# Quantised linears: rounding, transposes and copies run one token tile further ahead

### What is the reference?

```python
def _L0_ffn_ref(x, weight, bias):
    w_q, w_scale = _quantize_per_channel(weight)     # amax / 127, round, clip
    x_q, x_scale = _quantize_per_token(x_flat)       # the same for each token
    out = jnp.matmul(x_q, w_q.T) * x_scale * w_scale.T
    return out + bias
...
x = x + _L0_ffn_ref(_layernorm(x), L0_ffn_weight, L0_ffn_bias)   # stage pb
...                                                              # two transformer layers
x = x + _L0_ffn_ref(_layernorm(x), L0_ffn_weight, L0_ffn_bias)   # stage pd
```

### What was edited?

Four orders are changed in `phase_ffnq`. ScalarE applies the norm to tile tt+4, rounds tile tt+3 and copies tile tt+2 in the turn of tile tt (before: tt+3, tt+2 and tt+1, with the copy ahead of the rounding). TensorE transposes tile tt+2 behind the matmuls of tile tt (before: tile tt+1 ahead of them). VectorE rounds tile tt+2 and takes the maximum of tile tt+3 before it finishes tile tt (before: tt+1 and tt+2). No buffer, instruction shape or wait is added or taken away.

```diff
@@ scalar
-                for tt in range(3):
+                for tt in range(4):
                     apply(tt)
-                round1(0)
-                round1(1)
+                    if tt:
+                        round1(tt - 1)
                 evict(0)
+                evict(1)
                 for tt in range(NTT):
                     if tt:
                         square(tt - 1)
+                    if tt + 4 < NTT:
+                        apply(tt + 4)
                     if tt + 3 < NTT:
-                        apply(tt + 3)
-                    if tt + 1 < NTT:
-                        evict(tt + 1)
+                        round1(tt + 3)
                     if tt + 2 < NTT:
-                        round1(tt + 2)
+                        evict(tt + 2)
@@ tensor
                 turn(0)
+                turn(1)
                 for tt in range(NTT):
-                    if tt + 1 < NTT:
-                        turn(tt + 1)
                     t.wait_ge(*sem["ev"].at(tt + 1))
...
                         m.then_inc(sem["mm"].h)
+                    if tt + 2 < NTT:
+                        turn(tt + 2)
@@ vector
                 amax(0)
                 amax(1)
                 round2(0)
+                amax(2)
+                round2(1)
                 for tt in range(NTT):
-                    if tt + 1 < NTT:
-                        round2(tt + 1)
                     if tt + 2 < NTT:
-                        amax(tt + 2)
+                        round2(tt + 2)
+                    if tt + 3 < NTT:
+                        amax(tt + 3)
                     post(tt)
```

### Where does the old version spend its time?

The page is one execution under the profiler, slowest core; times in us unless marked ns, Lnnn a source line. Parts: engine busy times, 40 slices in busy tenths (PEclk is TensorE's granted clock), DMA queues, the critical chain, the costliest instruction groups (busy, mean ns, idle before and its releaser), DMA issues. The chain is left out here.

```text
span 3239.4 us, 59745 instructions; the slowest of 8 cores (3205.7 to 3239.4 us)
## 1 busy us (share of the span) xinstructions
PE 2738.8 (85%) x24176; PEld 1438.5 (44%) x24176; DVE 838.4 (26%) x1783; ACT 1763.5 (54%) x1916; POOL 228.0 (7%) x175
## 2 busy tenths in 40 slices
PE   0799785659999997899999879999987899999756
PEld 0466542234444444454444444454444544444322
DVE  3333445551221220310101342122110401101245
ACT  4311144459999999552032159999998641031133
POOL 1100003100000000001001000000000001001031
PEclk9999887779999999999999989999999999999758
DMA  9900102132111101056766531111120247557521
GB/s 203 66 2 2 27 1 79 66 50 30 21 24 21 28 11 28 9 70 70 74 78 68 51 47 24 21 28 21 21 37 1 38 67 77 66 78 92 103 77 67
DMA packets 268460, 157.74 MB, mean 49 GB/s; under 512 B 212512, under 2 KB 249632, under 8 KB 268064
## 3 DMA queue, kind: packets, MB, share of 16 engines
q0 software_dynamic: 242864, 92.28, 27.1%
q1 hardware_dynamic: 25328, 61.63, 6.6%
HBM read 214.71 MB, written 18.88 MB: 72 GB/s over the span
## 5 line engine op out<-in xcount | busy, mean ns | idle before, releaser
L1333 ACT ACTIVATE XTMPF<-cpsS_l,cNEGC 128x1024 bf16<-128x1024 f32 x1024 | 1098.1, 1132 | 31.6 <-PE cpsS_l L1294 29.6
L1278 PE MATMUL cpsV_l<-cVB_l,XTMPF 128*128 128x65 bf16 x8192 | 428.3, 195 | 39.6 <-DVE BIG L1378 37.8
L1476 PE MATMUL dpsH_l<-XNFM,WBUF 128*128 128x512 bf16 x2048 | 442.7, 379 | 3.5 <-PEq L1071 3.5
L1278 PEld LDWEIGHTS cpsV_l<-cVB_l,XTMPF 128*128 128x128 bf16 x8192 | 306.3, 98 | 277.8 <-issue 277.8
L1236 PE MATMUL cpsp_l<-XNFM,WBUF 128*128 128x512 bf16 x1024 | 300.7, 386 | 15.9 <-DMA WBUF<-bwq 15.8
L1476 PEld LDWEIGHTS dpsH_l<-XNFM,WBUF 128*128 128x128 bf16 x2048 | 200.2, 98 | 244.7 <-issue 3.9
L1503 ACT ACTIVATE BIG<-dpsH_l,cB1C 128x512 bf16<-128x512 f32 x128 | 87.9, 689 | 367.3 <-PE dpsH_l L1476 367.3
L1536 DVE COPY SOFT<-dpsH_l 128x512 f32<-128x512 f32 x64 | 44.3, 692 | 833.4 <-PE dpsH_l L1489 828.1
L1293 PE MATMUL cpsS_l<-cQBA_l,cKBA_l 64*128 64x512 bf16 x512 | 194.8, 380 | 56.3 <-ACT XTMPF L1333 56.3
L1489 PE MATMUL dpsH_l<-BIG,WBUF 128*128 128x512 bf16 x1024 | 235.2, 383 | 4.3 <-ACT cHID_l L1503 4.1
L1489 PE MATMUL dpsH_l<-cHID_l,WBUF 128*128 128x512 bf16 x1024 | 235.7, 384 | 0.0
(11 more groups left out here) (267 smaller groups left out, 2996.1 us busy)
## 6 DMA issues: line engine op xcount, KB each, us to landing
WBUF<-bw POOLq DMA_DIRECT2D x64, 1024.0 KB, 11.5
X<-x SPq DMA_DIRECT2D x4, 2048.0 KB, 20.2
spill<-X SPq DMA_DIRECT2D x16, 512.0 KB, 2.6
cKBA_l<-cKAB_l SPq DMA_DIRECT2D x32, 256.0 KB, 3.4
XTMPF<-spill SPq DMA_DIRECT2D x16, 512.0 KB, 4.5
y<-X SPq DMA_DIRECT2D x16, 512.0 KB, 2.6
XNFM<-fw SPq DMA_DIRECT2D x4, 1024.0 KB, 17.6
BIG<-wqkv POOLq DMA_DIRECT2D x16, 256.0 KB, 28.1
```

The lines of the kernel that those rows point to most:

```text
L1278: m = t.matmul(psV[i // 4][:, (i % 4) * 65:(i % 4 + 1) * 65], ut(s)[:, i * 128:(i + 1) * 128], VB[h // 2 % 2][:, (h % 2) * 1040 + kb * 65: ...
L1333: sc.activation(out=ut(s), in_=psS[s % 2][:, :], func=AF.Exp, bias=CNEGC[:, c:c + 1], scale=0.125).then_inc(sem["exp"].h)
L1476: m = t.matmul(psH[k % 4][:, :], WBUF[:, o:o + 128], fm(c, half * 1024 + tg * 512, 512), start=(c == 0), stop=(c == NCH - 1))
```

### What were the times without the change?

| what | value |
|---|---|
| median of 3 runs | 3222.36 us (3219.26 to 3365.57) |
| profiled execution, its own time | 3241.03 us |
| its span, slowest core (core 7) | 3239.4 us |
| spans of the 8 cores | 3205.7 to 3239.4 us |
| busy share of the span, PE / DVE / ACT / POOL | 85% / 26% / 54% / 7% |
| stage pb, first to last matmul of L968 | 503.4 to 639.9 us |
| stage pd, first to last matmul of L968 | 3095.3 to 3233.8 us |
| first scaling (L1002) in pb / in pd | 508.55 us / 3100.51 us |
| idle time of PE that ended with a rounded tile, pb from 500 us on | 45.4 us in 14 waits |

### What did the forecast say?

With the wait off the path, the busier of VectorE and TensorE bounds at 6.5 us a tile; each quantised stage falls from 134 to 97.5 us, both give 72 us: 3222 - 72 = 3150 us, range 3128 to 3182.

### What happened to the run time?

Change in run time: -3.0%.

The changed kernel takes 3130.1 us (lowest 3128.7) where the kernel before took 3222.4: a gain of 92 us. The ratio of the runs compared is 0.970, with a 95% interval of 0.967 to 0.973. The first profile of the changed kernel fell on an execution in which all eight cores had a granted clock of only 0.86, and such executions are left out of every comparison of times; the rows here are of a second profile, which took 3133.8 us (span 3132.2 us, slowest core 5, clock 0.954).

What follows compares the result with a forecast made beforehand.

Steps and rivals of the forecast that it cites:

- The wait leaves the path and the busier engine bounds: Both quantised stages: waits for the rounded tile, 47.7 us in the last and 45.4 in the other, leave the path.
- VectorE needs 6.0 us a tile, because GpSimd's overlap becomes common: Both quantised stages: VectorE needs about 4.7 us a tile, estimated at 6.0 with drains and adds stretched by GpSimd.
- The clock will be mostly, not always, at the upper level, so take 6.5 us: Both quantised stages: TensorE needs 5.0 us a tile at clock 0.90, near 7.4 at the lower level; 6.5 taken.
- The two stages take 134 us each before and give 72 us: First to last scaling, 15 tiles: 134 us becomes 97.5, a gain of 36 us per quantised stage, 72 in both.
- With the gaps gone the clock rises: TensorE in the quantised stages: granted clock, 0.61 for half the stage, was expected mostly at the upper level.
- The change puts the transposes a tile ahead: Both quantised stages: rounding and transposes go a tile ahead, so TensorE finds its next tile copied; idle was 3.03 us.
- The longer start stays hidden: Start of each quantised stage: the first scaling waits for the bias and GpSimd, so the longer start costs nothing.
- The way to the other side: Both quantised stages: 7.8 us a tile, only 34 us gained, 3188 us; chance of within 2% 0.38, slower 0.02.

### Why was the prediction right in direction and too small in size?

The main cause of the gain is a dependence ring through the program order of VectorE, which the change cuts. Before, VectorE rounded tile tt+2 only behind the scaling and the add of tile tt, which wait for the matmuls of tile tt; TensorE stood idle until that rounding was done. With VectorE's order alone put back the kernel took 3245.0 us, 0.7% more than before: nothing of the gain of 92 us is left without it. With VectorE's new order alone the last stage had 53 of its 56 us (slowest core of each profile).

- **The wait leaves the path and the busier engine bounds.** Right. VectorE was busy 53% of the two stages before (145 of 276 us) and about 90% after, and in the steady state of the last stage it waited for nobody, at 5.00 us a tile. With GpSimd's addition cut to 8 of 1024 columns, which shortens VectorE's operations and nothing of TensorE's, the kernel fell to 3109.3 us.
- **VectorE needs 6.0 us a tile, because GpSimd's overlap becomes common.** This is the term that was mis-sized. In stage pb it held: VectorE's add took 1.90 us on average and a tile 6.0 us in the steady state. In the last stage it did not: GpSimd's addition fell beside the maximum and the scalings, VectorE's add stayed at 1.30 us on average, and a tile took 5.0 us. The reason is read from the program and the trace, and no run changed it alone: ScalarE sets GpSimd free after the norm; in pb a square, which has to wait for VectorE's add, stands ahead of that norm. GpSimd's addition starts 0.3 us behind the scaling of a tile there and runs into the add, while in the last stage it starts 1.65 us ahead of the scaling and is over before the add. The forecast took the danger from one stretched add (2.46 against 1.23 us) and applied it to both stages.
- **The clock will be mostly, not always, at the upper level, so take 6.5 us.** The margin of 0.5 us for TensorE's clock wasn't needed. TensorE's 16 matmuls and 8 transposes take about 4.2 us at the upper level and 4.7 to 4.9 us at a granted clock near 0.8, both below VectorE's 5.0. So 15 tiles took 86.8 and 77.5 us (86.9 and 79.8 by the medians of the cores) instead of 97.5 each.
- **The two stages take 134 us each before and give 72 us.** The 134 us are the last stage of the slowest core of one profile, at a low granted clock; the medians of the eight cores are 131.2 and 126.2 us. So the starting point was 11 us too long and the forecast for after 28 us too long, and the two errors in part cancel: 91 us gained instead of 72. That is why 3150 us was predicted and 3130 us measured, near the lower end of the range of 3128 to 3182 us; without the first error the forecast would have been near 3160 us.
- **With the gaps gone the clock rises.** Right: it was 0.91 and 0.96 in the two stages after, and 0.76 and 0.75 before. It now has a size too. With TensorE kept busy in the gaps by matmuls that nobody reads, and the ring untouched, the clock rose to 0.96 and 0.98 and the kernel took 3189.8 and 3194.5 us, about 30 of the 92 us. So the clock alone is about a third of the gain, or somewhat more, since GpSimd's addition fell on more of VectorE's adds in that run.
- **The change puts the transposes a tile ahead.** Wrong as a description. TensorE's instruction sequence is the same in both kernels; only VectorE and ScalarE issue in another order.
- **The longer start stays hidden.** Right: the first scaling came 14.8 us behind the first normalisation in both stages, before the change 17.2 us in pb and 14.2 us in the last stage, as it waits for GpSimd's first addition (3.7 us of idle time in each after the change).
- **The way to the other side** (the clock stays at 1.2 GHz, 7.8 us a tile) did not come about. The forecast did not see a second ring, which was nearer: in pb VectorE's new order with ScalarE's old one gives 138.1 us where it was 131.8, since the square of a finished tile then stands ahead of the rounding that VectorE waits for. The change moves ScalarE's rounding a tile ahead as well, and that keeps the ring open.

### What carries over to other kernels?

Where engines that run in order hand tiles round a ring, write out each engine's instruction sequence and ask which operation of the next tile stands behind one that waits for this tile's result; a low busy share on every engine at once was the sign here (TensorE 66%, VectorE 53%). Move that operation ahead on every engine of the ring, for one engine moved alone may close another ring. Then price the bound that is left from the duration of its operations one by one, and look at what runs beside each of them, since a reordering decides that too. Take the length of a stage from all cores, not from the slowest one alone.

### What did the runs show of the hardware?

VectorE's operations differ in how they stand GpSimd's addition of 128x1024 f32 (2.35 us). The add of two SBUF tiles went from 1.23 us to between 1.6 and 3.2 us, longer the more of GpSimd's addition was left when it could start, and the rounding of f32 to bf16 from 0.69 to 2.8 us, while the maximum (1.21 us) and the scaling out of PSUM (0.75 us) kept their length beside it. The stretched add ends with GpSimd's end and its own length, as if it had waited; in the timeline of the changed pb:

```profile
553.69 1.41 DVE L1004 SCALAR_TENSOR_TENSOR SOFT<-pbps,SMALL,pbWSB 128x512 f32<-128x512 f32 x2
...
553.99 2.36 POOL L901 TENSOR_TENSOR X<-X,pbBB 128x1024 f32<-128x1024 f32 x1 [3.67 <-ACT pbXF L908]
...
555.20 2.23 DVE L1012 SCALAR_TENSOR_TENSOR X<-SOFT,X 128x1024 f32<-128x1024 f32 x1
```

GpSimd ends at 556.35, VectorE's add at 557.43, 1.08 us later, near the add's own 1.23 us. The Trainium skill, page "SBUF — State Buffer", section "Who interferes with whom", says that a VectorE instruction with two SBUF inputs contends with a GpSimd instruction that reads SBUF, that one in a 2-port mode contends with GpSimd too, that whoever issues first keeps the shared ports for the whole instruction, and that a reduction never contends. The trace agrees for the add, the maximum and the scaling with one input in PSUM: the first is held up, the others are not. The rounding is held up as well; that it runs in a 2-port mode is not shown by any run here. The order of issue shows too: with VectorE's order put back, an add that began at 3183.89 us in pd kept its 1.22 us, and GpSimd's addition, which began 0.04 us behind it, took 3.38 us instead of 2.35.

With TensorE kept busy in the gaps the granted clock was 0.96 to 0.98. With idle times of about 3.0 us in every 10.2 us it was 0.61 over 75 us of stage pd, that is, mostly the lower level of 1.2 GHz. But it was not fixed by the gap alone: the same stage later showed 0.90 with gaps of 3.0 to 4.3 us, other cores had 0.87 to 0.90 in the same stage of the same execution, and with VectorE's order put back, where TensorE waited 4.4 us a tile, pb had 0.80. What raises it again with the gaps still there stayed open.
